# Splitting and storing the attention weights on ScalarE, VectorE and SyncE, and a new order of projections, turns and rounding in a fused decoder layer

## The chip, the cores and the metric

The kernel runs on one core of one Trainium2 chip. The metric is the device time of one execution in microseconds (us). Five engines of the core run their own instruction streams and meet at semaphores: TensorE (PE; its weight loads are listed as PEld), VectorE (DVE), ScalarE (ACT), GpSimd (POOL) and SyncE (SP), the last of which only issues transfers here.

## What is computed

One decoder layer over x of 4 batches x 512 tokens x 512 channels, in float32, in three stages, each followed by a layer norm of x plus its result:

```python
x = _layernorm(x + attn(x))           # 1: 16 heads of 32, ternary weights, tokens rounded to 8 bits
x = _layernorm(x + xattn(x, ctx))     # 2: 8 groups of 2 query heads of 128; self attention and attention over ctx (64 rows)
x = _layernorm(x + ffn(x))            # 3: 64 experts, 8 of them per token
# within xattn, for each of q, qx, k, v:
xq = fp8(clip(x / in_scale, -448, 448))        # in_scale has one value per channel
y  = einsum('bsi,oi->bso', xq * in_scale, wq) * w_scale
```

In stage 2 the kernel folds in_scale into the weights. Scaled weights are kept as two float16 numbers, a high half and what is left of it, the low half, and each product is the sum of both.

## The kernel before

**First attention (stage 1).** The loop runs over the 4 batches; within one, queries and keys of 4 heads form a quad, and the 4 quads are worked off in turn, each in six steps of score tiles. PE makes score tiles, DVE takes row maxima (`row_max`, line 1236) and joins two exponentials (`best`, line 1256), ACT makes the exponentials (lines 530 and 534). `cut_max` (lines 1245 to 1248) packs the maxima of a quad, and PE turns them (`maxima`, line 747) before it makes that quad's keys. At the start of a batch `act_quant` rounds the tokens (line 1097 writes them), PE turns and projects them, and DVE scales the first products (`scaled`, line 1224). At its end `act_quant` runs on the attention's result, and DVE adds the projection to x (line 1300).

**The weights of stage 2 on their way through stage 1.** They are 8 groups of 768 columns for each of 4 blocks (k) of 128 channels. In each batch POOL takes two groups (`scale_weights`): four multiplications by in_scale (line 422), a conversion to the high half (line 431), a subtraction for the low half (line 433), and a store to the DRAM buffer `wbd` (line 435), which stage 2 loads group by group. All of this comes after POOL's four subtractions for the quads (line 449). Before stage 2 DVE, POOL and SP wait for these stores, and DVE waits also for the last store of x (`x1d`, line 374).

**Second attention (stage 2).** The loop runs over 32 groups of work: 4 batches x 8 groups. While `group(it)` attends, it also prepares the next group f = it + 1. Its steps i = 0 to 9 are written out by hand, in the same order on every engine: `scores` (line 901), `turned` (PE, line 932; needs DVE's `normal`, line 1405), `attend` (value products, line 945), `project` (line 873: "q" makes two query heads of a token tile j, "kv" its key and value), `tile_stats` (DVE; for odd j it waits for the key and value, line 1338, and hands variances to POOL, line 1411), `pair_scales` (line 1348), `normed` (ACT, line 586). After the last steps come `unit` 0 to 4 (PE turns of the normalised tiles, line 897; ACT copies them out, line 597; unit 5 belongs to the context and is made in batches 0 and 2), then `opening` (the first scores of the next group) and the output projection (line 1028), for which DVE has to round the attention's results (`fp8_bits`, lines 1191 to 1206, five passes over 2048 columns). `unit(f, 0)` waits for all normalised tiles (z_u and z_d), unit 4 for ACT's copies of units 0 to 3.

In steps of some groups lies side work: in groups 2 to 5 of a batch PE turns the tokens of the next batch (`turn_tokens`), and in groups 3 to 6 DVE rounds them (`quantised`), in five pieces over the steps.

**Experts (stage 3)** run after it over 32 pairs and are not touched.

The order around the change, as the code has it:

```python
for when, j, what in ((0, 0, "q"), (1, 1, "q"), (1, 0, "kv"), (1, 1, "kv"),
                      (4, 2, "q"), (5, 3, "q"), (6, 2, "kv"), (7, 3, "kv")):
...
list(fp8_bits(yb, eb, cat.rearrange("p n c -> p (n c)"), s["cat_ok"]))
```

## Time and profile before

| | us |
|---|---|
| median of 3 runs (2821.55 to 2826.03) | 2823.37 |
| the profiled execution | 2808.84 |
| its span, first to last instruction | 2807.0 |
| stage 1 (weights rounded first, then batches at 38, 207, 374 and 541) | 0 to 701 |
| from stage 1 to the first group of stage 2 | 701 to 790 |
| 32 groups of stage 2, 48 to 54.5 each | 790 to 2420 |
| stage 3 | 2420 to 2807 |

Times below are counted from the span's start. Over the whole span PE is busy for 75%, DVE for 61%, ACT for 36%, POOL for 18%, but the stages differ, so each is read by itself. PEclk is the granted TensorE clock as a share of full speed; it has two levels, 1.0 (2.4 GHz) and 0.5 (1.2 GHz).

### The profile page before, as it was taken

To read this page: it belongs to the slowest core of one execution; us is meant where nothing else is said; L and a number is where in the kernel's file an instruction comes from. 1 tells how busy PE (TensorE), PEld (TensorE's weight loads), DVE (VectorE), ACT (ScalarE), POOL (GpSimd) and SP (SyncE) were. 2 spreads that over 40 slices of the span, in tenths; PEclk is the share of its full clock that TensorE was granted. 3 is DMA by queue.
4 is the path that set the end of the run, shared out by engine and by line. 5 is a ranking of instruction groups with operands and counts; after the bars stand their busy time and mean duration, and the time that the engine had idled before them with its cause. 6 is when DMAs were issued, how large, how long until landed. Compare 5 with 4: busy or idle time off the path is not lost. (4 is left out here: it accounts for less than half of the span.)

```text
span 2807.0 us, 40337 instructions
## 1 busy us (share of the span) xinstructions
PE 2118.0 (75%) x15066; PEld 1344.1 (48%) x15066; DVE 1716.5 (61%) x4507; ACT 1005.4 (36%) x2043; POOL 495.8 (18%) x437
## 2 busy tenths in 40 slices
PE   3766757666288888889898888898888988456672
PEld 1332323333266666666666666666666665322220
DVE  6556465554657777676777786776776666531124
ACT  1333424333144434434444444344344444111112
POOL 3305041140001101010010010010010000034453
PEclk9676766857689999999999999999999999678896
DMA  3212021010311111221111221111121110679997
GB/s 116 67 37 77 1 66 32 16 46 2 123 39 54 62 47 39 72 76 42 50 39 61 61 94 61 47 47 54 33 90 46 39 31 8 226 255 299 293 274 227
DMA packets 63031, 234.87 MB, mean 84 GB/s; under 512 B 10560, under 2 KB 15808, under 8 KB 51456
## 3 DMA queue, kind: packets, MB, share of 16 engines
q1 hardware_dynamic: 32144, 150.91, 14.5%
q0 software_dynamic: 17824, 54.08, 8.7%
q10 hardware_dynamic: 12880, 27.41, 3.0%
q8 instruction: 119, 1.95, 0.3%
q14 instruction: 64, 0.52, 0.1%
HBM read 212.04 MB, written 42.88 MB: 91 GB/s over the span
## 5 line engine op out<-in xcount | busy, mean ns | idle before, releaser
L497 ACT ACTIVATE region<-ps 128x512 f32<-128x512 f32 (+3 forms) x408 | 238.5, 599 | 562.3 <-PE ps L932 303.4
L873 PE MATMUL ps<-heavy 128*128 128x256 f16 (+1 forms) x4096 | 371.8, 247 | 44.6 <-issue 22.4
L873 PEld LDWEIGHTS ps<-heavy 128*128 128x128 f16 x4096 | 320.5, 98 | 127.0 <-issue 54.5
L411 POOL TENSOR_TENSOR region<-region,mhalf 128x10 f32<-128x10 f32 (+1 forms) x80 | 138.3, 1729 | 1353.0 <-DVE region L1320 1353.0
L901 PE MATMUL ps<-region 128*128 128x512 f32 (+1 forms) x1024 | 355.4, 480 | 27.5 <-ACT region L597 25.9
L611 ACT ACTIVATE region<-ps,region 128x512 f32<-128x512 f32 x256 | 178.4, 697 | 268.0 <-DVE region L1377 267.4
L945 PEld LDWEIGHTS ps<-region 128*128 128x128 f32 x2048 | 248.7, 192 | 38.6 <-issue 30.3
L945 PE MATMUL ps<-region 128*128 128x128 f32 x2048 | 263.0, 277 | 0.4 <-DVE region L1398 0.3
L1377 DVE TENSOR_REDUCE region<-ps 128x1 f32<-128x512 f32 x256 | 175.5, 686 | 89.6 <-PE ps L901 89.6
L692 PE MATMUL ps<-region 32*128 32x384 f16 (+3 forms) x1536 | 140.5, 390 | 105.7 <-DVE region L1236 75.5
L586 ACT ACTIVATE region<-ps,region 128x128 f32<-128x128 f32 x512 | 189.6, 471 | 83.1 <-DVE region L1348 83.1
L1256 DVE SCALAR_TENSOR_TENSOR region<-region 128x768 f32<-128x768 f32 (+1 forms) x96 | 144.1, 1502 | 94.6 <-ACT region L534 94.6
L932 PE MATMUL ps<-ident,region 128*128 128x128 f32 x1024 | 158.0, 277 | 57.2 <-DVE region L1405 54.2
L901 PEld LDWEIGHTS ps<-region 128*128 128x128 f32 x1024 | 167.5, 224 | 61.9 <-ACT region L597 36.6
L1236 DVE TENSOR_REDUCE region<-ps 128x2 f32<-128x1024 f32 (+3 forms) x128 | 101.6, 819 | 144.8 <-PE ps L740 144.8
L1028 PE MATMUL ps<-heavy,region 128*128 128x512 f16 x512 | 146.4, 441 | 24.6 <-DVE x L1472 11.7
L932 PEld LDWEIGHTS ps<-ident,region 128*128 128x128 f32 x1024 | 114.4, 141 | 100.9 <-DVE region L1405 88.1
L597 ACT ACTIVATE region<-ps,hln 128x512 f32<-128x512 f32 (+1 forms) x176 | 126.6, 746 | 71.6 <-PE ps L897 69.0
L530 ACT ACTIVATE region<-ps 128x768 f32<-128x768 f32 (+1 forms) x96 | 84.7, 882 | 188.3 <-PE ps L734 170.4
L1398 DVE TENSOR_SCALAR region<-ps,inv_smooth 128x512 bf16<-128x512 f32 x128 | 95.8, 748 | 91.3 <-PE ps L945 81.9
L897 PE MATMUL ps<-ident,region 128*128 128x128 f32 x640 | 98.1, 286 | 66.8 <-ACT region L597 41.3
L692 PEld LDWEIGHTS ps<-region 32*128 32x128 f16 x1536 | 60.0, 113 | 154.0 <-issue 107.8
(240 smaller groups left out, 3234.5 us busy)
## 6 DMA issues: line engine op xcount, KB each, us to landing
heavy<-wbd SPq DMA_DIRECT2D x32, 1536.0 KB, 6.3
heavy<-in_w1v1T SPq DMA_DIRECT2D x32, 1536.0 KB, 10.3
heavy<-in_wprojT POOLq DMA_DIRECT2D x32, 512.0 KB, 4.9
region<-in_w2a ACTq DMA_DIRECT2D x29, 512.0 KB, 5.3
wbd<-heavy POOLq DMA_DIRECT2D x8, 1536.0 KB, 5.4
region<-in_wkvxT SPq DMA_DIRECT2D x16, 512.0 KB, 3.9
region<-in_w2b ACTq DMA_DIRECT2D x29, 256.0 KB, 5.8
heavy<-in_wbT POOLq DMA_DIRECT2D x8, 768.0 KB, 6.8
```

Of the source, the lines that this page charges most:

```text
L411: nc.gpsimd.tensor_tensor(out, in_, mhalf[0:out.shape[0], 0:n], ALU.pow).then_inc(done, 1)
L497: nc.scalar.activation(out, in_, ACT.Copy, scale=scale).then_inc(done, 1)
L586: ins = nc.scalar.activation(zu[:, j, u, :], src, ACT.Identity, scale=rB[:, j // 2, c:c + 1], bias=nB[:, j // 2, c:c + 1])
L611: nc.scalar.activation(pB[:, i % 2, :], bank[5 + i % 2][:], ACT.Exp, bias=mx[:, 1, i:i + 1], accum_out=mx[:, 2, i:i + 1]).then_inc(s["pB_o ...
L692: mm(out, halves[rows, g, part1, blk1], halves[rows, g, part2, blk2], start=first, stop=False, skip_group_check=True)
L873: last = mm(out, xq[:, f // G % 2, q, k, blk], wb[:, f % 2, part, k, c:c + w], start=(n == 0), stop=(n == 7))
L901: return mm(out, uf[:, q, blk], keys, start=True, stop=True)
L932: last = nc.tensor.transpose(bank[3 + i % 2][:, t * P:(t + 1) * P], pB[:, i % 2, t * P:(t + 1) * P], ident[:])
L945: last = mm(bank[7][:, blk], vB[:, it % 2, t, :], pt[:, t, blk], start=(t == 0), stop=(t == J - 1))
L1028: last = mm(bank[j % 2][:], cat[:, n, j * P:(j + 1) * P], wproj[:, it % 2, n * D:(n + 1) * D], start=(n == 0), stop=(n == NY - 1))
L1256: v.scalar_tensor_tensor(out=p, in0=p, scalar=EXP_RATIO, in1=e2[:, m % 2, :].rearrange("p (h s) -> p h s", h=2)[:, :, 0:w], op0=ALU.mult, ...
L1377: v.tensor_reduce(mx[:, 1, i:i + 1], bank[5 + i % 2][:], AX.X, ALU.max, negate=True).then_inc(s["max_ok"], 1)
```

## The change

The weights are no longer split on POOL. They are now taken by blocks of channels, one block k in each batch, all 8 groups at once (6144 columns). ACT multiplies by in_scale and writes the high half at the end of the batch (four copies, behind the copy of `sums`); DVE writes the low half in four instructions (`low_weights`): for blocks 0 to 2 at the start of the next batch, behind the rounding of its tokens, and for block 3 in the last batch ahead of the additions of line 1300. SP stores both halves to `wbd`, in rows of 768 columns. In stage 2 the key and value products of token tiles 2 and 3 come one step earlier; units 0 and 1 stand between the last value products; the turn of the next batch's tokens moves from step 5 to step 0; and the rounding of the results is cut in three: two quarters of the columns in steps 5 to 7, one ahead of the last output, one behind it.

```diff
+WEIGHTS = ((2, 0, 2 * GD), (3, 2 * GD, 2 * GD), (0, 4 * GD, GD), (1, 5 * GD, GD))
...
             for b in range(B):
...
                 sp.dma_start(x1d[b], x_first).then_inc(s["x1_out"], 16)
...
+                sp.wait_ge(s["lo_ok"], (b + 1) * 4)
+                for n in range(2):
+                    sp.dma_start(wbd[:, :, n, b, :].rearrange("g p c -> p g c"), cut_wb[:, n]).then_inc(s["cut_out"], 16)
...
-                for g in range(2 * b, 2 * b + 2):
-                    scale_weights(g)
+                if b + 1 in (2, 3):
+                    pool.wait_ge(s["lo_ok"], b * 4)
+                    raw_weights(b + 1)
...
                 copy(sums, bank[7][:], s["sums_ok"])
+                act.wait_ge(s[f"raw_in{b % 2}"], (b // 2 + 1) * 16)
+                act.wait_ge(s["cut_out"], b * 2 * 16)
+                act.wait_ge(s["lo_ok"], b * 4)
+                for q, c, w in WEIGHTS:
+                    copy(cut_wb[:, 0, :, c:c + w], raw_wb[:, b % 2, :, c:c + w], s["hi_ok"], scale_in[:, q, b:b + 1])
                 turned(J)
...
-                                          (4, 2, "q"), (5, 3, "q"), (6, 2, "kv"), (7, 3, "kv")):
+                                          (4, 2, "q"), (5, 3, "q"), (5, 2, "kv"), (6, 3, "kv")):
...
                 attend(5)
+                if front:
+                    unit(f, 0)
                 attend(6)
                 if front:
-                    unit(f, 0)
+                    unit(f, 1)
                 attend(7)
                 if front:
-                    for n in range(1, NU + 1):
+                    for n in range(2, NU + 1):
                         unit(f, n)
...
+            def low_weights(k):
+                dve.wait_ge(s["hi_ok"], (k + 1) * 4)
+                for q, c, w in WEIGHTS:
+                    v.scalar_tensor_tensor(out=cut_wb[:, 1, :, c:c + w], in0=raw_wb[:, k % 2, :, c:c + w],
+                                           scalar=scale_in[:, q, k:k + 1], in1=cut_wb[:, 0, :, c:c + w], op0=ALU.mult,
+                                           op1=ALU.subtract).then_inc(s["lo_ok"], 1)
...
                 act_quant([xin[:, b % 2, j, :] for j in range(J)], 0, b, token_scales)
+                if b > 0:
+                    low_weights(b - 1)
                 dve.wait_ge(s["R_ok"], b + 1)
...
+                if b == B - 1:
+                    low_weights(b)
                 dve.wait_ge(s["x1_out"], b * 16)
...
-            for r in range(2):
-                dve.wait_ge(s[f"cut_out{r}"], G // 2 * 16)
+            dve.wait_ge(s["cut_out"], K * 2 * 16)
...
+                    if i == 5:
+                        of_context = rounded(2, 4)
+                    if 5 <= i <= 7:
+                        next(of_context, None)
+                        next(of_context, None)
                     beside(i)
                 if front:
                     last_normed(f)
+                list(rounded(0, 1))
                 output(1, s["oT_ps"], (it + 1) * NS)
-                dve.wait_ge(s["y_ok"], (it + 1) * NY)
-                dve.wait_ge(s["pr_ps"], it * J)
-                list(fp8_bits(yb, eb, cat.rearrange("p n c -> p (n c)"), s["cat_ok"]))
+                list(rounded(1, 2))
```

**SP, from the end of the third batch to the first loads of stage 2, before** (wbd is the DRAM buffer of the split weights, x1d that of x, heavy the on-chip buffer of both):

```order
L372 DMA heavy<-in_x 128x4x512 [waits prA_ok]
L374 DMA x1d<-heavy 128x2048 [waits prA_ok] x2
L355 DMA region<-in_condT 128x4x64 [waits kvx_ps,cut_out1,cut_out0]
L355 DMA region<-in_condT 128x4x64
L360 DMA heavy<-wbd 128x6144
```

The same stretch of SP's queue after the change:

```order
L372 DMA heavy<-in_x 128x4x512 [waits prA_ok]
L374 DMA x1d<-heavy 128x2048 [waits prA_ok]
L380 DMA wbd<-heavy 128x8x768 [waits lo_ok]
L380 DMA wbd<-heavy 128x8x768
L374 DMA x1d<-heavy 128x2048 [waits prA_ok]
L380 DMA wbd<-heavy 128x8x768 [waits lo_ok]
L380 DMA wbd<-heavy 128x8x768
L355 DMA region<-in_condT 128x4x64 [waits kvx_ps,cut_out]
L355 DMA region<-in_condT 128x4x64
L360 DMA heavy<-wbd 128x6144
```

Two stores of weights now stand behind each store of x on SP's queue, and everything that SP issues for stage 2 stands behind the last pair.

**PE, the end of a group of stage 2, before** (L945 is `attend`, four products each; L873 `project`, here a key and value; L932 `turned`; L897 `unit`):

```order
L945 MATMUL ps<-region 128x128 x4
L873 MATMUL ps<-heavy 128x128 x16
L932 MATMUL ps<-ident,region 128x128 x4
L945 MATMUL ps<-region 128x128 x4
L873 MATMUL ps<-heavy 128x128 x16
L932 MATMUL ps<-ident,region 128x128 x4
L945 MATMUL ps<-region 128x128 x4
L932 MATMUL ps<-ident,region 128x128 x4
L945 MATMUL ps<-region 128x128 x12
L897 MATMUL ps<-ident,region 128x128 x4
L945 MATMUL ps<-region 128x128 x4
L897 MATMUL ps<-ident,region 128x128 x16
```

The same place after it (L932 is `attend`, L860 `project`, L919 `turned`, L884 `unit`):

```order
L860 MATMUL ps<-heavy 128x128 x16
L919 MATMUL ps<-ident,region 128x128 x4
L932 MATMUL ps<-region 128x128 x4
L919 MATMUL ps<-ident,region 128x128 x4
L932 MATMUL ps<-region 128x128 x4
L919 MATMUL ps<-ident,region 128x128 x4
L932 MATMUL ps<-region 128x128 x8
L884 MATMUL ps<-ident,region 128x128 x4
L932 MATMUL ps<-region 128x128 x4
L884 MATMUL ps<-ident,region 128x128 x4
L932 MATMUL ps<-region 128x128 x4
L884 MATMUL ps<-ident,region 128x128 x12
```

The last key and value stands one turn earlier, the first unit behind value products 4 and 5 instead of 4 to 6, and products 6 and 7 each stand behind a unit.

**DVE, steps 7 and 8 of a group (no side work), before** (L1333 and L1338 are the statistics of `tile_stats`, L1315 to L1320 its variances, L1403 and L1405 `normal`):

```order
L1333 BN_STATS region<-ps 128x6 x3
L1338 BN_STATS region<-ps 128x6 [waits kv_ps]
L1338 BN_STATS region<-ps 128x6
L1341 TENSOR_SCALAR region<-ps,scal 128x256 [waits dve_main]
L1315 BN_AGGR region<-region 128x2 x10
L1317 TENSOR_TENSOR region<-region,us 128x10 [waits dve_main]
L1320 TENSOR_SCALAR region<-region 128x10 [waits dve_main]
L1403 RECIPROCAL region<-region 128x1 [waits pB_ok]
L1405 TENSOR_SCALAR region<-region 128x512 [waits dve_main]
```

After it:

```order
L1331 BN_STATS region<-ps 128x6 x3
L1336 BN_STATS region<-ps 128x6 [waits kv_ps]
L1336 BN_STATS region<-ps 128x6
L1339 TENSOR_SCALAR region<-ps,scal 128x256 [waits dve_main]
L1313 BN_AGGR region<-region 128x2 x10
L1315 TENSOR_TENSOR region<-region,us 128x10 [waits dve_main]
L1318 TENSOR_SCALAR region<-region 128x10 [waits dve_main]
L1195 TENSOR_TENSOR region<-region 128x1024 [waits dve_main]
L1401 RECIPROCAL region<-region 128x1 [waits pB_ok]
L1403 TENSOR_SCALAR region<-region 128x512 [waits dve_main]
```

One pass of the rounding (L1195, 1024 columns) now stands between the variances and `normal`.

## Rows read from the trace of the kernel before

**Rows 1.** Busy of PE, PEld, DVE, ACT, POOL; clock, DMA, GB/s: batch 1.

```profile
208.00:375.00 167.00, 113.99 (x973) 50.94 (x971) 93.46 (x146) 57.49 (x74) 42.46 (x26) 0.70 0.17 51
```

**Rows 2.** Timeline of DVE, batch 1: start, us, instruction, idle before it.

```profile
230.89 1.10 DVE L1245 TENSOR_SCALAR region<-region 128x16 f16<-128x16 f32 x1
...
245.60 6.02 DVE L1256 SCALAR_TENSOR_TENSOR region<-region 128x1024 f32<-128x1024 f32 x1 [0.89 <-ACT region L534]
...
252.41 3.04 DVE L1256 SCALAR_TENSOR_TENSOR region<-region 128x1024 f32<-128x1024 f32 x1
...
256.30 5.82 DVE L1256 SCALAR_TENSOR_TENSOR region<-region 128x768 f32<-128x768 f32 x1
...
263.09 0.18 DVE L1245 TENSOR_SCALAR region<-region 128x16 f16<-128x16 f32 x1
...
281.24 1.22 DVE L1256 SCALAR_TENSOR_TENSOR region<-region 128x1024 f32<-128x1024 f32 x1 [0.42 <-ACT region L534]
```

**Rows 3.** Timeline of POOL in the same batch.

```profile
244.79 5.73 POOL L422 TENSOR_TENSOR heavy<-heavy,scale_in 128x1024 f32<-128x1024 f16 x4
...
254.44 6.86 POOL L433 TENSOR_TENSOR heavy<-heavy 128x3072 f16<-128x3072 f32 x1
```

**Rows 4.** Timeline of PE in the same batch.

```profile
233.13 1.12 PE L747 MATMUL ps<-ident,region 128*128 128x128 f32 x4 [3.34 <-DVE region L1248]
...
264.41 0.66 PE L747 MATMUL ps<-ident,region 128*128 128x128 f32 x4
...
275.37 0.82 PE L692 MATMUL ps<-region 32*128 32x512 f16 x12
...
291.80 0.66 PE L747 MATMUL ps<-ident,region 128*128 128x128 f32 x4
```

**Rows 5.** Timeline of DVE at the start of that batch.

```profile
213.02 1.28 DVE L1224 SCALAR_TENSOR_TENSOR region<-ps,wmean,region 128x1024 f32<-128x1024 f32 x1 [3.26 <-PE ps L680]
```

**Rows 6.** Timeline of ACT around the same start.

```profile
190.24 0.60 ACT L497 ACTIVATE region<-ps 128x512 bf16<-128x512 bf16 x1 [11.52 <-PE ps L673]
...
214.34 1.06 ACT L497 ACTIVATE region<-region 128x1024 f16<-128x1024 f32 x1 [2.89 <-DVE region L1224]
```

**Rows 7.** Timeline of DVE from stage 1 to stage 2.

```profile
696.83 0.75 DVE L1300 SCALAR_TENSOR_TENSOR heavy<-ps,sa,heavy 128x512 f32<-128x512 f32 x1 [3.25 <-PE ps L822]
...
706.01 2.47 DVE L1102 BATCH_NORM_STATS2 st<-x 128x6 f32<-128x512 f32 x4 [5.14 <-DMA x1d<-heavy]
```

**Rows 8.** SP's line 337 in stage 2: second and third of three stores.

```profile
L337 SPq DMA_DIRECT2D acc<-heavy x2: 499/988/1476, 1626.3 to 1626.9; - x2
...
DMA to landing us min/median/max: 8.0/9.0/10.0
```

**Rows 9.** Timeline of PE, the end of group 3 of batch 3.

```profile
2201.81 0.66 PE L932 MATMUL ps<-ident,region 128*128 128x128 f32 x4 [1.45 <-DVE region L1405]
2202.47 2.94 PE L945 MATMUL ps<-region 128*128 128x128 f32 x24
2205.93 0.66 PE L897 MATMUL ps<-ident,region 128*128 128x128 f32 x4 [0.52 <-ACT region L586]
...
2211.84 2.86 PE L901 MATMUL ps<-region 128*128 128x512 f32 x18 [0.87 <-ACT region L597]
```

**Rows 10.** Timeline of DVE in the same stretch.

```profile
2199.06 0.50 DVE L1338 BATCH_NORM_STATS2 region<-ps 128x6 f32<-128x128 f32 x2 [1.94 <-PE ps L873]
...
2208.31 0.69 DVE L1191 TENSOR_SCALAR region<-region 128x2048 bf16<-128x2048 bf16 x1
...
2210.49 1.23 DVE L1201 TENSOR_TENSOR region<-region 128x2048 bf16<-128x2048 bf16 x1
```

**Rows 11.** As rows 1: groups 4 and 5 of batch 0, all groups.

```profile
993.40:1044.20 50.80, 43.58 (x320) 32.21 (x319) 39.10 (x113) 22.48 (x50) 5.41 (x4) 1.00 0.19 53
1044.20:1098.50 54.30, 48.12 (x320) 34.78 (x319) 39.15 (x112) 22.49 (x50) 5.41 (x4) 0.91 0.17 50
...
790.00:2420.00 1630.00, 1413.05 (x9966) 1027.85 (x9964) 1160.98 (x3431) 700.78 (x1566) 161.94 (x118) 0.96 0.18 53
```

More of the change, by code:

```diff
@@ L122, in build @@
         ([2, S], F32), ([4 * S], BF16), ([4 * S], BF16))
-    x_first = zln
     rw = sb("rw", [P, K, E], F32)
@@ L472, in _ @@
             pool.wait_ge(s["prA_ok"], B * J)
-            for r in range(2):
-                pool.wait_ge(s[f"cut_out{r}"], G // 2 * 16)
+            pool.wait_ge(s["cut_out"], K * 2 * 16)
             output_weights(0)
@@ L623, in group @@
                         row_turned(b - 1, g - 2, 7)
-                    if i == 6 and b + 1 < B and 2 <= g <= 5:
-                        token_turned(b + 1, g - 2, 2)
                     if i >= 3:
@@ L631, in group @@
                         high(0)
+                    if i == 1 and b + 1 < B and 2 <= g <= 5:
+                        token_turned(b + 1, g - 2, 2)
                     if i == 2:
@@ L998, in group @@
                         turned(0)
+                    if i == 0 and b + 1 < B and 2 <= g <= 5:
+                        pe.wait_ge(s["z_u"], f * J)
+                        pe.wait_ge(s["v_ok"], f * NP)
+                        turn_tokens(b + 1, g - 2, 2)
                     if i == 2 and b > 0 and 2 <= g <= 5:
@@ L1304, in _ @@
             dve.wait_ge(s["x1_out"], B * 16)
-            for r in range(2):
-                dve.wait_ge(s[f"cut_out{r}"], G // 2 * 16)
+            dve.wait_ge(s["cut_out"], K * 2 * 16)
             def variances(slot, w, carry, then):
@@ L1413, in group, with rounded @@
                     spare = router(b - 1)
+                def rounded(first, last):
+                    dve.wait_ge(s["y_ok"], it * NY + (2 if first == 2 else 3 + first))
+                    dve.wait_ge(s["pr_ps"], it * J)
+                    cols = slice(first * S, last * S)
+                    return fp8_bits(yb[:, cols], eb[:, cols], cat.rearrange("p n c -> p (n c)")[:, cols], s["cat_ok"])
                 def beside(i):
```

40 lines of the change are left out of this document (9 added, 31 removed).

## The prediction, made before the changed kernel was run

> **What bounds the kernel now.** I read the busy times by stage first, then the timelines of the engines at the places that the diff touches. No engine fills stage 1: in a batch of 167 us PE is busy for 114 and DVE for 93, and PE's clock is at 0.70 [rows 1]. So a wait in the chain PE - DVE - ACT of score tiles counts there, and PE's clock falls on top of it. In stage 2 PE is busy for 1413 of 1630 us at a clock of 0.96 [rows 11], so it nearly sets the time, less its waits at the end of a group. Stage 3 is not touched.
>
> The reader should look at one line of DVE in stage 1. The joining of exponentials takes 1.22 us for 1024 columns at 281.24 [rows 2]. The same instruction takes 6.02, 3.04 and, with 768 columns (0.95 expected from the former), 5.82 us between 245 and 262, and a 16-column instruction takes 1.10 instead of 0.18 [rows 2]. Each long one ends shortly after a piece of POOL's weight work: the multiplications end at 250.5, the subtraction at 261.3 [rows 3]. DVE stands still while POOL works. This happens in each of the four batches, in its first quad.
>
> **POOL's weight work is taken away: the gain.** The excess on DVE is 4.8 + 1.8 + 4.9 us for the three, 13 per batch with the small ones; not all of it is on the path. I followed the first quad of batch 1 again with the durations of undisturbed instructions, PE at its half clock as there. The packing of the maxima starts at 230.89 and PE's turn waits for it until 233.13 [rows 2, 4]; undisturbed three instructions of 0.18 us [rows 2] need 0.5, so 1.7 us are gained. From there the chain runs: score tiles, row maximum, exponentials, joining, four times, then the value products of the first step. The next turn comes at 264.41 [rows 4]; without the stalls it comes at 259.5 on the old clock, 4.9 us earlier, now set by PE. Together 6.6; batches 0 and 3 show the two turns 1.2 us closer together, so I take 5.5 there: 24 us in all. As a check, the same steps in the undisturbed second quad take 16.4 us, 275.37 to 291.80 [rows 4]; in my replay at half clock they take 18.2. There the clock is at full for part of the time; I allow half of the difference, 0.9 per batch. **Minus 28 us**; bounds 14 (only the packing and half of the rest) and 42 (full clock through the quad).
>
> **ACT's high halves.** Per batch two copies of 2048 columns and two of 1024. A copy of 1024 columns between on-chip buffers takes 1.06 us [rows 6], so about 6.2 in all. They stand behind the copy of the sums, where ACT waits 11.52 us for PE's turns [rows 6]: hidden with 5 us to spare. Without that cover it would be 6 per batch. Their inputs are loaded a batch ahead.
>
> **DVE's low halves.** No row shows this instruction in float16. The same operation in float32 needs 1.22 us per 1024 columns [rows 2], so two of 2048 and two of 1024 need 7.0. A different operation with two 16-bit inputs does 2048 columns in 1.23 [rows 10], which would give 3.8. I take 7.0, the row of the same operation. At the start of batches 1 to 3 DVE is idle for 3.26 us before it scales the first products [rows 5], so these come 3.7 later. PE has projections queued for most of that. It then waits for the first value copy, which stands on ACT behind two high halves of 1.06 [rows 6], 1.3 us and once more 0.5: score tiles start 1.9 later. **Plus 5.7** for three batches (bounds 0 and 11). In the last batch the low halves stand where DVE waits 3.25 us for the projection [rows 7]: the additions to x, and PE's last two tiles behind them, end **3.7 later** (bounds 0.5 and 5). The Trainium skill (Vector Engine (DVE) Microarchitecture Reference, section 5.1 Performance modes) names copies, casts, tensor_scalar and tensor_tensor as the operations that get the packed mode for 16-bit data, and this operation is not among them. By that the 7.0 holds, and no row here shows it; with 3.8 the sum below would be some 8 us lower.
>
> **The store before stage 2.** So far all weight stores have long landed when DVE waits 5.14 us for the store of x [rows 7]. Now the two stores of block 3, 1.5 MB each, stand behind it on SP's queue, and DVE, POOL and SP wait for them. Stores of 1 MB queued one behind the other landed 2.6 us apart: issued at 1626.3 and 1626.9, landed 8.0 and 10.0 us after [rows 8]. So 3 MB need **7.7 us more** (bounds 5 and 15, since their rows are 1536 bytes and those had 2048). Behind DVE's wait stands the whole start of stage 2, token statistics first; nothing hides it. The Trainium skill (DMA: Bandwidth & Descriptors, section Bandwidth) puts the limit between a core and its memory at about 358 GB/s, slower than these rows. By that the two stores would need 8.8 us, and the sum would be 1 us higher. The stores of blocks 0 to 2 run while nobody waits.
>
> **The groups of stage 2.** In a group without side work DVE waits 1.94 us for the last key and value [rows 10] and PE then 1.45 for DVE [rows 9]. The product moved up ends 1.3 us earlier. But another 0.9 of products now stands ahead of the last scores, so DVE's last row maximum comes later, and its statistics start only 1.05 earlier. A rounding pass of 1024 columns (half of 1.23 [rows 10], 0.7 with its start) then stands before `normal`: 0.4 is left of PE's 1.45. The variances stand ahead of that pass, so all normalised tiles are ready 1.0 earlier, and unit 0 starts then. It has one value product less in front, so PE's wait there grows from 0.52 [rows 9] to 0.9. From unit 0 to the opening it was 5.91 us (2205.93 to 2211.84 [rows 9]). Now two value products stand in this stretch, not one, a third of 2.94 each [rows 9]; of the second, 0.65 stays on the path, since unit 4 still waits for four copies of ACT. Gain 0.4 per group, 19 groups: 7.4. In the twelve groups where DVE also rounds tokens it has no idle time left; the three passes ahead (2.0) and the one behind use up what the earlier product gives: 0, but 0.4 lost in the three that turn no tokens. The token turn moves to a place where PE waits for ACT or DVE: 0.44 in the three groups that turn without rounding; in the others DVE sets the time. In the last group PE waits for the whole rounding, about 4.8 us of passes like 0.69 and 1.23 [rows 10]; a quarter needs 1.8: 3.1. Together **minus 10.6** (bounds 0 and 25). If no unit waited for ACT any more, it would be far more; unit 4 speaks against it.
>
> **PE's clock in stage 2.** Groups 4 and 5 of batch 0 do the same work in 50.8 and 54.3 us, at clocks of 1.00 and 0.91 [rows 11]: half speed for some 10 us costs 3.5. A mean of 0.96 says that some 130 us of the stage are at half speed, 13 such groups' worth. Before each fall PE had waited several times in the group's tail. The waits after the change are as long, and longer in groups that round tokens. I take **plus 5** (minus 14 to plus 30).
>
> **Sum.** -28 + 5.7 + 3.7 + 7.7 - 10.6 + 5 = -16.5 us. The profiled execution would go from 2808.84 to 2792. It lies 14.5 under the median of the runs; I take the difference off the median: 2807.
>
> **Rivals.** (a) The clock comes back: stage 1 gains its 42, and half of the falls in stage 2 stay away (-14 for +5). Less waiting in stage 1 speaks for it, the unchanged tail of the groups against: -49, 2774 to 2790, about 2781 with part of each. (b) Most of DVE's stall is hidden: the chain waits for PE and ACT instead, stage 1 gains 14. For it speaks PE's half clock there, against it that PE is waiting: 2821. (c) Slower: the waits lumped before unit 0, unit 4 and `turned` make PE's clock fall in ten more groups, 3.5 each: 2837. It decides from seven groups more. The clock of 0.91 beside 1.00 in like groups shows how near the edge they stand; that the waits sum to no more speaks against it. (d) Slower: the two stores take 15 us each, as neither half has a long row: 2829; it decides from 30 us for both on.
>
> **How the numbers follow.** A measurement of this kernel can tell about 0.2%, 5.6 us, from no change. Forecast 0.52 and (a) 0.15 are faster; (b) 0.18 is the same; (c) 0.10 and (d) 0.05 are slower. Around the forecast the bounds of stage 1 and of the clock weigh most, some 14 either way; the range reaches from the middle of (a) to between the forecast's upper end and the slower cases: 2787 to 2829.
>
> **What would show it.** Right: no joining over 1.3 us in stage 1; its first quad 6 to 9 us shorter; score tiles of batches 1 to 3 some 2 late; DVE's wait before stage 2 near 13 instead of 5.14; low halves of 7.0 per batch; PE's wait before the last turn 1.0 to 1.3 and before unit 0 near 0.9; groups of 47.8 instead of 48.2. Wrong: joinings as long as before, a clock under 0.94 over the groups, or low halves under 4.

## The result and the profile after the change

The changed kernel takes 2780.37 us (median of 4 runs, 2777.97 to 2786.52) against 2822.46 for the kernel before, measured beside it: a ratio of 0.9857, 95% interval 0.9832 to 0.9883. Measured again later beside another set of runs of before, it took 2785.11 against 2814.81: 0.9901, interval 0.9885 to 0.9916. So the change gains 30 to 42 us by the medians. The forecast was 16.5 us and a range that ended at 2787; the gain is nearly two to two and a half times as large.

The two profiled executions, 2808.84 and 2777.97 us, lie 30.9 us apart. Cut at the same events in both programs, they give:

| stretch | before, us | after, us | difference |
|---|---|---|---|
| start, batch 0 | 206.3 | 198.2 | -8.2 |
| batch 1 | 167.2 | 163.8 | -3.4 |
| batch 2 | 167.2 | 163.8 | -3.4 |
| batch 3, to the last addition | 160.1 | 161.6 | +1.6 |
| DVE waits for the stores | 5.1 | 12.7 | +7.6 |
| preparation of stage 2, with group 0 | 131.0 | 131.7 | +0.7 |
| groups 1 to 31 | 1573.0 | 1553.1 | -19.9 |
| stage 3 | 397.0 | 391.1 | -5.9 |

Two thirds of it lie in the groups, where the forecast had -5.6.

Busy times by stretch after the change, columns as in [rows 1]: batch 1, groups 1 to 31.

```profile
198.19:362.00 163.81, 115.37 (x971) 51.09 (x973) 87.76 (x149) 63.26 (x78) 10.63 (x10) 0.71 0.16 49
831.93:2385.02 1553.09, 1340.20 (x9646) 984.18 (x9646) 1156.49 (x3615) 679.07 (x1517) 165.76 (x112) 0.98 0.17 52
```

POOL's 42 us of batch 1 are down to 10.6. Over groups 1 to 31 the mean clock is 0.98; the kernel before shows 0.96 over the same groups:

```profile
837.00:2410.02 1573.02, 1369.23 (x9646) 994.73 (x9646) 1121.43 (x3305) 678.06 (x1517) 154.79 (x112) 0.96 0.17 51
```

Added up from the clock's records, PE is at half speed for 119.5 us of these groups before and for 68.3 us after.

DVE in batch 1 after the change (timeline; the answers to [rows 2, 5, 7]): low halves, first scaling, packing, joinings, and the wait before stage 2.

```profile
201.52 7.00 DVE L1200 SCALAR_TENSOR_TENSOR heavy<-heavy,scale_in 128x2048 f16<-128x2048 f16 x4
208.44 3.66 DVE L1221 SCALAR_TENSOR_TENSOR region<-ps,wmean,region 128x1024 f32<-128x1024 f32 x3
...
225.86 0.17 DVE L1242 TENSOR_SCALAR region<-region 128x16 f16<-128x16 f32 x1
...
238.85 1.23 DVE L1253 SCALAR_TENSOR_TENSOR region<-region 128x1024 f32<-128x1024 f32 x1 [0.89 <-ACT region L516]
...
242.33 1.23 DVE L1253 SCALAR_TENSOR_TENSOR region<-region 128x1024 f32<-128x1024 f32 x1 [0.89 <-ACT region L516]
...
245.05 0.96 DVE L1253 SCALAR_TENSOR_TENSOR region<-region 128x768 f32<-128x768 f32 x1 [0.18 <-ACT region L516]
...
700.22 1.88 DVE L1091 BATCH_NORM_STATS2 st<-x 128x6 f32<-128x512 f32 x3 [12.74 <-DMA wbd<-heavy]
```

The joinings that took 6.02, 3.04 and 5.82 us [rows 2] take 1.23, 1.23 and 0.96. The low halves take 7.00. The last line's wait has become 12.74 us and ends with the weights' store.

PE in the same batch (the answer to [rows 4]).

```profile
218.67 1.14 PE L679 MATMUL ps<-region 32*128 32x384 f16 x6 [1.54 <-DVE region L1221]
...
226.38 1.11 PE L734 MATMUL ps<-ident,region 128*128 128x128 f32 x4 [1.62 <-DVE region L1245]
...
252.89 0.66 PE L734 MATMUL ps<-ident,region 128*128 128x128 f32 x4
```

From turn to turn the first quad takes 26.51 us; before it took 31.28 [rows 4]. The first line shows a price that I had not foreseen. The third score tile takes 1.14 us, the time at half clock. In the kernel before it takes 0.66:

```profile
225.02 0.66 PE L692 MATMUL ps<-region 32*128 32x384 f16 x6 [1.54 <-DVE region L1224]
```

By the clock's records it falls at the same distance from the batch's start in batches 1 to 3 of both kernels, 20.9 us after PE's first instruction. The tiles now come 1.8 us later, so the third and fourth run behind that point instead of in front of it.

PE at the end of a plain group (the answer to [rows 9]).

```profile
2183.02 0.66 PE L919 MATMUL ps<-ident,region 128*128 128x128 f32 x4 [0.92 <-DVE region L1403]
2183.68 2.05 PE L932 MATMUL ps<-region 128*128 128x128 f32 x16
2186.91 0.66 PE L884 MATMUL ps<-ident,region 128*128 128x128 f32 x4 [1.18 <-ACT region L573]
2187.40 1.06 PE L932 MATMUL ps<-region 128*128 128x128 f32 x8
...
2191.76 0.66 PE L884 MATMUL ps<-ident,region 128*128 128x128 f32 x4 [1.10 <-ACT region L584]
2193.28 2.86 PE L888 MATMUL ps<-region 128*128 128x512 f32 x18 [0.87 <-ACT region L584]
```

From unit 0 to the opening it is now 6.37 us (2186.91 to 2193.28), not 5.91. PE's waits from the last turn to the output projection sum to 5.1 us, 5.2 before; mainly their places have changed.

### The profile page after: what moved, and what is told of

The parts are those of the page before. It is cut to its first block and busy times, and to the rows that moved or that the text cites. A ratio compares the mean times of both kernels' runs of the same rounds, so it can differ in the third digit from the quotient of the medians.

```text
span 2776.1 us, 40683 instructions
## 1 busy us (share of the span) xinstructions
PE 2093.6 (75%) x15058; PEld 1333.4 (48%) x15066; DVE 1730.6 (62%) x4843; ACT 1029.4 (37%) x2059; POOL 378.9 (14%) x377
## 5 line engine op out<-in xcount | busy, mean ns | idle before, releaser
L860 PE MATMUL ps<-heavy 128*128 128x256 f16 (+1 forms) x4096 | 367.5, 247 | 44.2 <-issue 21.9
L860 PEld LDWEIGHTS ps<-heavy 128*128 128x128 f16 x4096 | 320.8, 98 | 127.4 <-issue 54.0
L888 PE MATMUL ps<-region 128*128 128x512 f32 (+1 forms) x1024 | 342.1, 462 | 27.6 <-ACT region L584 26.0
L413 POOL TENSOR_TENSOR region<-region,mhalf 128x10 f32<-128x10 f32 (+1 forms) x80 | 149.7, 1871 | 1327.3 <-DVE region L1318 1327.3
L932 PEld LDWEIGHTS ps<-region 128*128 128x128 f32 x2048 | 254.3, 194 | 38.7 <-issue 30.4
L932 PE MATMUL ps<-region 128*128 128x128 f32 x2048 | 271.3, 279 | 0.5 <-DVE region L1396 0.4
L919 PE MATMUL ps<-ident,region 128*128 128x128 f32 x1024 | 158.1, 277 | 53.2 <-DVE region L1403 50.2
L1253 DVE SCALAR_TENSOR_TENSOR region<-region 128x768 f32<-128x768 f32 (+1 forms) x96 | 100.4, 1046 | 98.1 <-ACT region L516 98.1
L919 PEld LDWEIGHTS ps<-ident,region 128*128 128x128 f32 x1024 | 114.1, 141 | 97.3 <-DVE region L1403 84.9
L884 PE MATMUL ps<-ident,region 128*128 128x128 f32 x640 | 96.9, 284 | 80.1 <-ACT region L573 45.0
L1017 PE MATMUL ps<-heavy,region 128*128 128x512 f16 x512 | 131.3, 404 | 29.9 <-DVE x L1480 12.5
L1403 DVE TENSOR_SCALAR region<-region 128x512 f32<-128x512 f32 x256 | 124.5, 486 | 9.1
```

Source lines behind the costliest of these rows:

```text
L413: nc.gpsimd.tensor_tensor(out, in_, mhalf[0:out.shape[0], 0:n], ALU.pow).then_inc(done, 1)
L860: last = mm(out, xq[:, f // G % 2, q, k, blk], wb[:, f % 2, part, k, c:c + w], start=(n == 0), stop=(n == 7))
L888: return mm(out, uf[:, q, blk], keys, start=True, stop=True)
L919: last = nc.tensor.transpose(bank[3 + i % 2][:, t * P:(t + 1) * P], pB[:, i % 2, t * P:(t + 1) * P], ident[:])
L932: last = mm(bank[7][:, blk], vB[:, it % 2, t, :], pt[:, t, blk], start=(t == 0), stop=(t == J - 1))
L1017: last = mm(bank[j % 2][:], cat[:, n, j * P:(j + 1) * P], wproj[:, it % 2, n * D:(n + 1) * D], start=(n == 0), stop=(n == NY - 1))
```

## Experiments

### Each half of the change alone

`weights_only`: the kernel before with the new way of the weights, stage 2 as before.

```diff
-                for g in range(2 * b, 2 * b + 2):
-                    scale_weights(g)
+                if b + 1 in (2, 3):
+                    pool.wait_ge(s["lo_ok"], b * 4)
+                    raw_weights(b + 1)
...
+                for q, c, w in WEIGHTS:
+                    copy(cut_wb[:, 0, :, c:c + w], raw_wb[:, b % 2, :, c:c + w], s["hi_ok"], scale_in[:, q, b:b + 1])
```

> The kernel before with the new way of the weights alone; stage 2 as before. Theory (the parts add, each at the size that the two traces show in stage 1): -26 for the stall of VectorE that goes, +9 for the low halves at the start of batches 1 to 3, +4 for those of the last batch, +8 for the wait for the stores: 5 to 6 us below the kernel before, no joining over 1.3 us, stage 1 some 13 shorter, the wait before stage 2 near 12.7. The groups of stage 2 keep their 48.0 to 48.2 and a half-clock time near 120 us. Rival (most of the 42 us comes from the clock after a shorter stage 1): 25 us or more below, with a half-clock time in the groups near 70 us.

Measured: 2808.62 us, ratio to before 0.9977 (0.9964 to 0.9989), so 3 to 10 us faster. Busy times of its groups, of batch 1 and of the wait before stage 2:

```profile
832.92:2410.05 1577.13, 1374.28 (x9646) 997.44 (x9646) 1121.83 (x3305) 678.06 (x1517) 154.79 (x112) 0.96 0.18 51
199.41:363.31 163.90, 115.93 (x974) 51.25 (x973) 87.76 (x150) 63.22 (x78) 10.65 (x10) 0.71 0.16 48
688.80:701.54 12.74, 0.00 (x0) 0.00 (x0) 0.00 (x1) 0.00 (x0) 0.00 (x0) 0.59 0.91 329
```

Stage 1 is that of the changed kernel, stage 2 that of before; its half-clock time in the groups is 130 us, near the 119.5 of before. The forecast's terms for the weights sum to -10.9; the 3 to 10 measured are no more than that, so the rival of 25 us or more falls.

`groups_only`: the kernel before with the four edits of stage 2.

```diff
-                                          (4, 2, "q"), (5, 3, "q"), (6, 2, "kv"), (7, 3, "kv")):
+                                          (4, 2, "q"), (5, 3, "q"), (5, 2, "kv"), (6, 3, "kv")):
...
+                if front:
+                    unit(f, 1)
...
+                list(rounded(0, 1))
```

> The kernel before with the new order in stage 2 alone; the weights stay on GpSimd. By my terms of the groups without any change of the clock: -11, plain groups 47.8 long. Theory (the new order also takes falls of the clock away): -20 or more, half-clock time in the groups below 90 us instead of 120. Rival (the falls differ from run to run and have nothing to do with the order): -11, half-clock time 100 to 130 us.

Measured: 2783.91 us, ratio 0.9884 (0.9869 to 0.9900), some 33 us faster.

```profile
839.81:2390.04 1550.23, 1340.88 (x9646) 984.39 (x9646) 1156.68 (x3615) 679.19 (x1517) 165.87 (x112) 0.98 0.18 52
```

Half-clock time in the groups is 68.3 us, as in the changed kernel. So the clock rises with the order in stage 2, whatever stage 1 does, and this half is the larger one.

### Which part of the new order does it

Three kernels each undo one part in the changed kernel; `after_again` is that kernel beside them.

> The changed kernel once more, as the measure for the next three, which each undo one part of the order in stage 2. 32 to 42 us below the kernel before; half-clock time in the groups near 68 us.

`units_back`:

```diff
                 attend(5)
-                if front:
-                    unit(f, 0)
                 attend(6)
                 if front:
-                    unit(f, 1)
+                    unit(f, 0)
                 attend(7)
```

> The changed kernel, with unit 0 behind the value products 4 to 6 and units 1 to 4 behind product 7 again. By my terms of the groups: 0.4 us per plain group is lost, 7 in all, clock as in the changed kernel. Theory (the clock falls where the waits ahead of units 2 to 4 follow one another closely): 7 and some 10 more, half-clock time in the groups above 100 us instead of 68.

`products_back`:

```diff
-                                          (4, 2, "q"), (5, 3, "q"), (5, 2, "kv"), (6, 3, "kv")):
+                                          (4, 2, "q"), (5, 3, "q"), (6, 2, "kv"), (7, 3, "kv")):
```

> The changed kernel, with the key and value products of token tiles 2 and 3 in steps 6 and 7 again. DVE waits for the last of them for about 1.9 us again, and with the rounding pass behind it the last turn and all units come 1.0 to 1.3 later: 20 to 35 us lost over the 31 groups if nothing hides it. If the clock falls because of PE's long wait ahead of the last turn, half-clock time in the groups rises from 68 to over 100 us.

`rounding_back`:

```diff
-                list(rounded(0, 1))
                 output(1, s["oT_ps"], (it + 1) * NS)
-                list(rounded(1, 2))
+                dve.wait_ge(s["y_ok"], (it + 1) * NY)
+                dve.wait_ge(s["pr_ps"], it * J)
+                list(fp8_bits(yb, eb, cat.rearrange("p n c -> p (n c)"), s["cat_ok"]))
```

> The changed kernel, with the results rounded in one piece of 2048 columns behind the last output again. By my terms: 3.1 us are lost in the last group; the groups that round tokens get three passes of 2.0 us out of their steps and gain up to as much, plain groups gain 0.7 at most ahead of the last turn. So 0 to 20 us less, if the rounding still ends before the opening does; if PE waits for it ahead of the output projection, slower by 1 to 3 us per group. If the rounding in pieces is what keeps the clock up, half-clock time rises from 68 to over 100 us.

Measured, as ratios to before: `after_again` 0.9901 (0.9885 to 0.9916), `units_back` 0.9950 (0.9938 to 0.9962), `products_back` 0.9998 (0.9981 to 1.0015), `rounding_back` 0.9882 (0.9868 to 0.9897). Without the new place of the units half of the gain is lost, without the earlier products all of it. Without the pieces nothing is lost, though half-clock time rises, as the table below shows.

Then each part was put alone into the kernel before.

`units_only`:

```diff
                 attend(5)
+                if front:
+                    unit(f, 0)
                 attend(6)
                 if front:
-                    unit(f, 0)
+                    unit(f, 1)
```

> The kernel before with units 0 and 1 between the last value products and nothing else. At full clock a plain group should become longer by 0.46 to 0.48 us, as the stretch from unit 0 to the opening did (5.91 to 6.37): 48.7. If this order alone keeps the clock up, half-clock time in the groups falls from 120 to about 70 us and the groups get shorter by 5 to 10 in sum; if it needs the others, half-clock time stays at 100 to 130 and the groups are 10 to 15 longer.

`pieces_only`:

```diff
+                    if i == 5:
+                        of_context = rounded(2, 4)
...
+                list(rounded(0, 1))
                 output(1, s["oT_ps"], (it + 1) * NS)
...
-                list(fp8_bits(yb, eb, cat.rearrange("p n c -> p (n c)"), s["cat_ok"]))
+                list(rounded(1, 2))
```

> The kernel before with the rounding in pieces and nothing else. At full clock a plain group should become longer by about 0.4 and one that rounds tokens by 1.0 us, since DVE's passes now stand ahead of the last normalisation: some 20 in sum, less 3 in the last group. If the pieces alone keep the clock up, half-clock time falls to about 70 us and that is given back; else it stays at 100 to 130.

`products_only`:

```diff
-                                          (4, 2, "q"), (5, 3, "q"), (6, 2, "kv"), (7, 3, "kv")):
+                                          (4, 2, "q"), (5, 3, "q"), (5, 2, "kv"), (6, 3, "kv")):
...
+                    if i == 0 and b + 1 < B and 2 <= g <= 5:
+                        pe.wait_ge(s["z_u"], f * J)
+                        pe.wait_ge(s["v_ok"], f * NP)
+                        turn_tokens(b + 1, g - 2, 2)
```

> The kernel before with the key and value products one step up (and the token turn in step 0, which goes with them) and nothing else. At full clock a plain group should become shorter by 1.1 us, to 47.1, 25 to 35 in sum if the clock stays as before; but with less waiting outside the tail and the tail as before I expect more falls, as in units_back: half-clock time 130 to 170 us, and a gain of 10 to 20.

Measured: `units_only` 2813.98 us, 0.9995 (0.9977 to 1.0013); `pieces_only` 2849.00 us, 1.0124 (1.0089 to 1.0159); `products_only` 2787.51 us, 0.9913 (0.9881 to 0.9946). The expectations missed twice: no case had the pieces raise half-clock time above 130 us, and the products alone gain some 24 us, not 10 to 20. Busy times of their groups in this order:

```profile
843.50:2420.15 1576.65, 1346.84 (x9646) 986.95 (x9646) 1121.28 (x3305) 678.95 (x1517) 154.79 (x112) 0.97 0.18 51
```

```profile
836.95:2447.65 1610.70, 1402.97 (x9646) 1021.31 (x9646) 1159.87 (x3615) 678.46 (x1517) 165.78 (x112) 0.94 0.17 50
```

```profile
837.55:2386.92 1549.37, 1387.57 (x9646) 1005.82 (x9646) 1117.99 (x3305) 679.08 (x1517) 154.79 (x112) 0.95 0.18 52
```

That makes all eight combinations, one profile each; the rows with two new parts and with all have the new way of the weights too, the others not. "Plain" is one of the first two groups of batch 1 or 3 that stays at full clock, from the last accumulation before it to its own last one; "rounds" is one of batches 0 and 2 that turns and rounds tokens, at full clock too.

| new parts in the kernel | groups 1 to 31, us | of them at half clock | plain, us | rounds, us |
|---|---|---|---|---|
| none | 1573.0 | 119.5 | 48.04 | 50.78 |
| units | 1576.7 | 85.3 | 48.52 | 51.26 |
| pieces | 1610.7 | 194.6 | 48.41 | 51.15 |
| products | 1549.4 | 160.4 | 46.92 | 49.23 |
| units, pieces | 1579.9 | 116.1 | 48.89 | 51.19 |
| units, products | 1548.8 | 116.1 | 47.39 | 49.70 |
| pieces, products | 1568.3 | 156.1 | 47.28 | 50.22 |
| all | 1553.1 | 68.3 | 47.76 | 50.70 |

In a plain group at full clock the parts add up: the earlier products give 1.12 us, the units' new place costs 0.48 and the pieces cost 0.37. In a group that rounds tokens the products give 1.55 by themselves, and the pieces take 1.0 of it back. The units' place lowers half-clock time in all four pairs, by 34, 79, 44 and 88 us, and that more than pays for its 0.48 where the pieces are in the kernel: the groups get 31 and 15 us shorter. Alone they get 3.7 longer, beside the products 0.6 shorter. The half-clock times do not add up: the pieces add 75 us alone and take 48 away beside the other two. The products alone, with the token turn that goes with them, do as much in the groups as the whole change.

Half-clock time is not the order's alone. The two profiles with the whole old order have 119.5 and 129.7 us, the seven with the whole new order 68.3 (four times), 75.1 (twice) and 88.7 us; so a difference of 20 between two rows says little, one of 80 does. No run put the token turn back by itself.

### What GpSimd's work cost

`pool_back`: the changed kernel with GpSimd's old work on spare memory, a wait ahead of each instruction, none over 1024 columns.

```diff
+                    for n, (q, c, w) in enumerate(WEIGHTS):
+                        if n > 0:
+                            pool.wait_ge(s["busy"], at + n)
+                        nc.gpsimd.tensor_tensor(spare32[:, :, 0:w], raw_wb[:, b % 2, r * K:(r + 1) * K, c:c + w],
...
+                    for n in range(3):
+                        pool.wait_ge(s["busy"], at + 4 + n)
+                        nc.gpsimd.tensor_copy(spare16, spare32).then_inc(s["busy"], 1)
```

> The changed kernel, with GpSimd's old instructions (multiplication, conversion, subtraction, twice per batch, same places and sizes) put back on spare memory that nobody reads. Theory: the joinings of 6, 3 and 5.8 us return in each first quad, and with them 25 to 28 us, of the 26.3 that the traces show for the four batches. Rival (most of that stall was hidden behind PE and ScalarE): 14 us or less.

Measured: 2796.03 us, ratio 0.9932 (0.9919 to 0.9946). DVE and POOL in the first quad of batch 1:

```profile
245.20 1.43 DVE L1270 SCALAR_TENSOR_TENSOR region<-region 128x1024 f32<-128x1024 f32 x1 [0.89 <-ACT region L533]
...
248.68 1.90 DVE L1270 SCALAR_TENSOR_TENSOR region<-region 128x1024 f32<-128x1024 f32 x1 [0.89 <-ACT region L533]
```

```profile
243.66 7.82 POOL L441 TENSOR_TENSOR heavy<-heavy,scale_in 128x1024 f32<-128x1024 f16 x4
```

The changed kernel was not measured in this set; by the ratios this one is 9 us above its second measurement and 21 above its first, so the time alone does not decide. The rows do: the stall itself is not there. POOL does its old amount of work, and batch 1 takes 163.8 us as in the changed kernel. Here POOL gives way: its four multiplications take 7.82 us, not 5.73 [rows 3]. In its profile 5.4 of the 6.9 us by which its span exceeds that of the changed kernel lie in batch 0, some 2 of them ahead of the first scaled score tiles; the rest was not traced. So the amount of POOL's work alone did not make the stall.

`pool_long`: the old form, four multiplications with no wait between, and one conversion and one subtraction of 3072 columns.

```diff
+                    for n, (q, c, w) in enumerate(WEIGHTS):
+                        nc.gpsimd.tensor_tensor(spare32[:, :, c:c + w], raw_wb[:, b % 2, r * K:(r + 1) * K, c:c + w],
...
+                    nc.gpsimd.tensor_copy(spare16, spare32).then_inc(s["busy"], 1)
...
+                    nc.gpsimd.tensor_tensor(spare16b, spare32, spare16, ALU.subtract).then_inc(s["busy"], 1)
```

> The changed kernel, with GpSimd's old instructions put back on memory that nobody reads at the time, in their old form: four multiplications issued one behind the other with no wait between, one conversion and one subtraction of 3072 columns, twice per batch. In pool_back the same amount of work, with a wait ahead of each instruction and no piece over 1024 columns, left joinings of 1.43 and 1.90 us and a first quad as short as with no such work. Theory (VectorE gets in only where GpSimd pauses between two instructions): joinings of 6, 3 and 5.8 us again, batches 1 to 3 longer by 5 to 7 us each. Rival (the amount of GpSimd's work or its own memory made the stall before): joinings and batches as in pool_back.

Measured: 2800.72 us, ratio 0.9975 (0.9963 to 0.9988). DVE and POOL:

```profile
245.20 1.23 DVE L1270 SCALAR_TENSOR_TENSOR region<-region 128x1024 f32<-128x1024 f32 x1 [0.89 <-ACT region L532]
...
248.68 3.52 DVE L1270 SCALAR_TENSOR_TENSOR region<-region 128x1024 f32<-128x1024 f32 x1 [0.89 <-ACT region L532]
...
253.06 5.82 DVE L1270 SCALAR_TENSOR_TENSOR region<-region 128x768 f32<-128x768 f32 x1
```

```profile
241.53 6.80 POOL L442 TENSOR_TENSOR heavy<-heavy,scale_in 128x1024 f32<-128x1024 f16 x4
...
251.21 6.85 POOL L448 TENSOR_TENSOR heavy<-heavy 128x3072 f16<-128x3072 f32 x1
```

Two of the three stalls are back, in spare memory, so the memory of the old work was not the cause. Batches 1 to 3 are 3.4 us longer each, not the 5 to 7 expected; all that lies ahead of group 1 is 15 us longer. The first joining got in among the multiplications, which then took 6.80.

`pool_apart`: as `pool_long`, with a wait ahead of each multiplication.

```diff
                     for n, (q, c, w) in enumerate(WEIGHTS):
+                        pool.wait_ge(s["busy"], at + n)
```

> As pool_long, but GpSimd waits for the end of each multiplication before it issues the next; sizes unchanged, and the subtraction is still one instruction of 3072 columns. Theory (the pause decides): the joining that falls into the multiplications goes from 6 us to below 2.5, the one that falls into the subtraction stays near 5.8. Rival (the size of the single instruction decides): both as in pool_long.

Measured once, so the time decides nothing: 2792.03 us. The joinings take 2.44, 2.06 and 2.03 us. The long stall, expected at the joining that falls into the subtraction, has moved to the packing of 16 columns, which stands still until the subtraction ends:

```profile
242.03 2.44 DVE L1271 SCALAR_TENSOR_TENSOR region<-region 128x1024 f32<-128x1024 f32 x1 [0.89 <-ACT region L533]
...
252.23 4.65 DVE L1260 TENSOR_SCALAR region<-region 128x16 f16<-128x16 f32 x1
```

```profile
239.53 6.96 POOL L443 TENSOR_TENSOR heavy<-heavy,scale_in 128x1024 f32<-128x1024 f16 x4
...
250.25 6.59 POOL L449 TENSOR_TENSOR heavy<-heavy 128x3072 f16<-128x3072 f32 x1
```

With a pause between multiplications no joining waits for more than one of them; without it, one waited out the rest of four (6.02 in the kernel before) and one got in at once (`pool_long`). So the pause seems to be what makes it sure, and one long subtraction still blocks. Batch 1 takes 167.2 us here, as in `pool_long`, though by the end of its first quad it is only 1.8 us behind the changed kernel and `pool_long` 3.3. In all 17 profiles batches 1 and 2 take 160.4, 163.8 or 167.2 us to within 0.2, with one exception of 169.1: what a batch gains or loses came out in steps of 3.4 us. Why, these runs do not show. And no run has short instructions without the pause.

### The halves in other places

`in_gaps`: the changed kernel with the weights' halves in waits of the last two quads, and the weights' stores ahead of x's.

```diff
+                        if n == 4 and g >= 2:
+                            for q, c, w in WEIGHTS[2 * g - 4:2 * g - 2]:
+                                copy(cut_wb[:, 0, :, c:c + w], raw_wb[:, b % 2, :, c:c + w], s["hi_ok"], scale_in[:, q, b:b + 1])
...
-                if b > 0:
-                    low_weights(b - 1)
...
+                    if g == 3:
+                        low_weights(b, 0)
                     best(g, 4)
...
+                low_weights(b, 1)
                 dve.wait_ge(s["aT_ps"], b * J + 1)
```

> The changed kernel, with the high and low halves of block b in the waits of the last two quads of batch b (ScalarE ahead of its fifth pair of exponentials, where it waits 4.5 us; VectorE ahead of the fifth joining, where it waits 5.1, and ahead of the reciprocals, where it waits 4.0), and both stores ahead of the store of x. Theory (place sets the price): the 9 us at the starts, 4 us at the end of the last batch and 7.6 of the store wait go: 21 below the changed kernel, wait before stage 2 near 5. Rival (the chain of the last quads takes the low halves' 7.0 per batch instead): only the store's 7.6 and some 4 of the others, 8 to 12 below.

Measured: 2764.81 us, ratio 0.9816 (0.9796 to 0.9837); by the ratios 12 us below the changed kernel's first measurement and 24 below its second. Busy times of batches 1 and 3, then DVE in batch 3:

```profile
198.50:358.94 160.44, 113.86 (x973) 51.04 (x973) 87.87 (x149) 63.33 (x78) 10.66 (x10) 0.71 0.18 56
519.37:672.79 153.42, 113.47 (x972) 50.70 (x971) 81.43 (x122) 63.33 (x78) 10.11 (x9) 0.71 0.06 21
```

```profile
641.80 4.61 DVE L1202 SCALAR_TENSOR_TENSOR heavy<-heavy,scale_in 128x2048 f16<-128x2048 f16 x2
647.00 0.96 DVE L1253 SCALAR_TENSOR_TENSOR region<-region 128x768 f32<-128x768 f32 x1 [0.60 <-ACT region L516]
...
649.37 2.48 DVE L1202 SCALAR_TENSOR_TENSOR heavy<-heavy,scale_in 128x1024 f16<-128x1024 f16 x2
653.41 0.56 DVE L1284 RECIPROCAL region<-ps 128x64 f32<-128x64 f32 x1 [1.57 <-PE ps L803]
...
678.59 1.88 DVE L1093 BATCH_NORM_STATS2 st<-x 128x6 f32<-128x512 f32 x3 [5.80 <-DMA x1d<-heavy]
```

Batches 1 and 2 lose 3.4 us each against the changed kernel, batch 3 loses 8.2, the wait before stage 2 6.9: 21.9, as the theory of place had it. DVE still waits behind each of the low halves (0.60 and 1.57 us), so they cost nothing there.

Two kernels put this together with what the undone parts had shown. `gaps_mixed` rounds in one piece in the 12 groups that round tokens, `gaps_whole` in all but the last.

```diff
+    def cuts(it):
+        b, g = divmod(it, G)
+        return 1 if b + 1 < B and 3 <= g <= 6 else 3
...
-                list(rounded(0, 1))
+                if cuts(it) == 3:
+                    list(rounded(0, 1))
```

> in_gaps, and the results are rounded in one piece behind the last output in the 12 groups that round tokens too, in pieces in the other 20. The profiles give 50.70 us for such a group with pieces and 49.70 without, at full clock: 12 us below in_gaps if the clock stays as there (half-clock time in the groups 75 us). If the pieces are what keeps the clock up in these groups too, some 40 us more at half clock, and 0 to 3 us are left.

> in_gaps with the results rounded in one piece in all groups but the last. By the groups of rounding_back (1548.8 us, of them 3.2 in the last group too long) against those of in_gaps (1553.4): 7 to 8 below in_gaps, half-clock time in the groups near 112 us. Rival (the groups' falls of clock differ once more when stage 1 ends elsewhere): anything from -3 to -15.

Measured: `gaps_mixed` 2739.97 us, ratio 0.9756 (0.9738 to 0.9775); `gaps_whole` 2746.37 us, 0.9795 (0.9768 to 0.9822). Both beat the changed kernel; the groups of the first:

```profile
812.47:2342.15 1529.68, 1330.31 (x9646) 978.89 (x9646) 1141.18 (x3495) 678.98 (x1517) 161.38 (x112) 0.98 0.18 53
```

They are 24 us shorter than in `in_gaps` (17 by the ratios of the whole kernels): 12 groups at 1.0 us, and half-clock time 47.8 instead of 75.1 us. That is more than the 12 expected, and the excess goes with the clock again. `gaps_whole` gains 6 against `in_gaps` by the ratios, near the 7 to 8 expected, but not in the expected way: in its profile the groups take 1532.4 us, 21 fewer than in `in_gaps`, with half-clock time at 75.1 us instead of the 112 expected.

## Why the prediction was wrong

**The step that failed** is the clock in stage 2: "I take plus 5". The mean clock went up from 0.96 to 0.98, with 51 us less at half speed. The argument was that the waits after the change are as long. That was true of their sum, 5.1 us in the tail of the plain group for 5.2, and was no reason: with the whole order half-clock time fell from 119.5 to 68.3 us, and the units' place lowers it in all four pairs of the table. Of the groups' -19.9 some 6 us are the order at full clock in groups 1 to 30, and 1 to 3 the order in the last. So by subtraction the clock made -11 to -13, 16 to 18 us from my term. Rival (a), "half of the falls in stage 2 stay away", had this part right at -14; its other half, -42 in stage 1, did not happen. That 2780 lies in its range of 2774 to 2790 is luck.

**The groups at full clock** came out near the sum, but two sizes behind it were wrong. I let units 0 and 1 between the value products shorten the way to the opening: "Gain 0.4 per group". It became 0.46 longer (6.37 for 5.91 us), as each unit now waits for the products in front of it. The earlier products gave 1.12. Both errors nearly cancel: -0.28 per plain group for -0.4, -0.08 for 0 in the groups that round, +0.35 for +0.4 in those that turn no tokens. The last group's -3.3 for -3.1 is luck. PE's wait for the rounding fell by 2.8, but 1.6 were lost ahead of it, and the output itself ran at full clock instead of mostly half, another 2.1:

```profile
2403.36 5.87 PE L1028 MATMUL ps<-heavy,region 128*128 128x512 f16 x16 [5.64 <-DVE region L1206]
```

```profile
2380.46 3.77 PE L1017 MATMUL ps<-heavy,region 128*128 128x512 f16 x16 [2.84 <-DVE region L1195]
```

PE's waits were off likewise: 0.92 ahead of the last turn instead of 1.0 to 1.3, 1.18 ahead of unit 0 instead of 0.9.

**POOL's stall, minus 28.** In batches 1 to 3 it gave 6.5, 6.5 and 5.3 us (packing 1.7, first quad 4.8 or 3.6) for 6.6, 6.6 and 5.5. In batch 0, 8.0 went; 1.8 of them are a longer first projection ahead of it, which comes and goes between kernels with the same code there. That makes 24.5, and 26 with the projection; the allowance of 0.9 per batch for the clock was too much. That POOL's work was to blame, as I had it, is only half the cause: in `pool_back` as much of it, in short instructions with waits, leaves batches 1 to 3 as long as with none.

**The low halves** took 7.0 us per batch and made the first score tiles 1.8 late, as forecast. But then the clock fell in front of the tiles and not behind, and by the first quad's turn 1.8 had become 3.1 (25.43 us after the batch's start in `in_gaps`, 28.57 here): 9.3 for the three batches instead of 5.7, inside the bounds. The last batch lost 3.9 for 3.7. The Trainium skill (Vector Engine (DVE) Microarchitecture Reference, section 5.1 Performance modes) names copies, casts, tensor_scalar and tensor_tensor for the packed mode of 16-bit data. The trace agrees that this other operation runs without it: 2.35 us for 2048 float16 columns, where a tensor_tensor took 1.23 [rows 10]. ACT's high halves cost nothing on the path: from the fourth quad's turn to the next batch's start it is 54.0 us before and after.

**The store** cost 7.6 for 7.7. By the limit of 358 GB/s that the Trainium skill gives (DMA: Bandwidth & Descriptors, section Bandwidth) I estimate 8.8 for these 3 MB; the trace was faster, and the row of the same queue was the better measure.

**From profile to median.** I took the difference of the profiles off a median that lies 14.5 above the profiled run. The changed kernel's profile lies 2.4 below its own median, so some 11 us more went in the medians, 42.1, than in the profiles, 30.9. In the later set of runs the medians differ by 29.7 only, close to the profiles' 30.9. What makes before slower in one set of runs than in another stays open; the later sets ran on chips 2, 11, 1 and 13, so the chip may be part of it. Stage 3, the same code in all, takes 387 to 403 us in these profiles; its -5.9 here lies within that spread and cannot be put down to the change.

## What to carry to other kernels

Cost the clock by an experiment, not by the sum of waits: waits of the same sum, in another order, went with a higher clock. Where GpSimd must work beside VectorE, try its work in short instructions with a wait between them: in that form the same amount of work left batches 1 to 3 as long as with none, though batch 0 grew. The wait alone, beside one long subtraction, did not. And place a helper step by the wait that it can stand in: 7 us of DVE's work per batch cost 3.1 at the batch's start and nothing ahead of a joining that waited anyway.

## What the runs showed of the hardware

- A DVE instruction can wait for more than the GpSimd instruction at hand. The Trainium skill (SBUF — State Buffer, section Who interferes with whom) says that a DVE instruction with two SBUF inputs contends with a GpSimd instruction that reads SBUF, and that whoever issues first gets the shared ports for the whole instruction. Here a joining waited longer, until the end of four multiplications of at most 1024 columns, 6.02 us; with a wait between them the longest was 2.44 (2.52 in batch 0). It runs the other way too: POOL's four took 7.82 us where DVE got in, and 5.73 where DVE stood still.
- A 16-column instruction with one input, the packing, stood still for 4.65 us beside POOL's subtraction in `pool_apart`; undisturbed it takes 0.17.
- At the start of batches 1 to 3 the clock fell at a place in time, 20.9 us in, and not at a place in the program: score tiles that came 1.8 us later slid behind that point, and by the first quad's turn that had cost 1.3 more.
- The rounding in pieces alone raised half-clock time in the groups from 119.5 to 194.6 us; in a kernel with the units' new place beside it (and the new way of the weights) it was 116.1. Which of PE's pauses in a tail lets the clock fall is not settled by these runs.
